# Fourteen zero products ahead of a tile's transposes instead of eight, and five behind them, in an attention decoder layer

**Profile.** One profiled execution on the slowest core, in us unless ns is written; L12 is line 12 of the kernel. 1 busy time (PEld: TensorE's weight loads), 2 busy tenths in 40 slices (PEclk: granted clock), 3 DMA queues, 4 the chain that ended last, 5 costly groups with the idle time before them and its releaser, 6 DMA issues.

```text
span 165.4 us, 4023 instructions; the slowest of 8 cores (163.0 to 165.4 us)
## 1 busy us (share of the span) xinstructions
PE 154.2 (93%) x1556; PEld 133.4 (81%) x1556; DVE 98.5 (60%) x228; ACT 109.0 (66%) x339; POOL 85.0 (51%) x76
## 2 busy tenths in 40 slices
PE   7699999899999998897889999999999999999993
PEld 7489766677777965555588899989999999999992
DVE  4376976357638958898756859376543342514352
ACT  3176776599745857696325990999958768785700
POOL 4269335686754523677250005980659376493900
PEclk9969999999999999999999999999999999999999
DMA  5899999800000006999992000000599993000001
GB/s 82 235 298 314 326 322 305 275 4 4 0 4 0 4 2 204 291 261 322 297 328 87 0 0 0 4 0 0 186 334 269 313 306 124 0 0 4 0 0 63
DMA packets 13842, 23.02 MB, mean 139 GB/s; under 512 B 768, under 2 KB 10880, under 8 KB 13696
## 3 DMA queue, kind: packets, MB, share of 16 engines
q1 hardware_dynamic: 13824, 22.77, 44.6%
HBM read 22.51 MB, written 0.26 MB: 138 GB/s over the span
## 4 chain that ended last, share of the span: by engine, by line
PE 64%; DVE 12%; ACT 10%; issue 4%; DMA 3%; DVEq 2%; POOL 2%; SPq 1%; POOLq 0%
PE banks L1565 13%; PE banks L113 9%; PE banks L114 8%; PE banks L115 8%; PE banks L1239 6%; PE banks L1299 4%; DMA queries<-in_queries 3%; PE banks L1165 3%; DVE neg_max L862 3%; ACT col_prob L714 3%; PE banks L1197 2%; PE banks L1328 2%; DVE w_split_hi L1081 1%; ACT row_exp L736 1%; ACT log L720 1%
## 5 line engine op out<-in xcount | busy, mean ns | idle before, releaser
L389 POOL TENSOR_TENSOR prob<-prob,rsum 128x512 f32<-128x512 f32 (+2 forms) x24 | 23.8, 1000 | 20.7 <-DVE rsum L869 16.5
L567 ACT ACTIVATE prob<-banks,neg_max 128x256 f32<-128x256 f32 (+1 forms) x64 | 26.1, 429 | 7.9 <-DVE neg_max L862 7.4
L501 POOL TENSOR_TENSOR w_split_lo<-early_w,w_split_hi 128x2048 fp32r<-128x2048 f32 x4 | 19.1, 4792 | 19.1 <-DVE w_split_hi L1081 13.9
L1087 DVE TENSOR_TENSOR hid_lo<-banks,hid_hi 128x512 fp32r<-128x512 f32 x16 | 11.1, 692 | 24.7 <-ACT hid_hi L774 24.7
L501 POOL TENSOR_TENSOR w_split_lo<-late_w,w_split_hi 128x2048 fp32r<-128x2048 f32 x4 | 18.3, 4582 | 13.2 <-ACT w_split_hi L779 13.2
L769 ACT ACTIVATE banks<-banks,lasting 128x128 f32<-128x128 f32 x64 | 17.9, 345 | 3.0 <-PE banks L1565 2.7
L113 PE MATMUL banks<-w_split_hi,hid_hi 128*128 128x256 f32 x64 | 18.7, 292 | 0.5 <-DVE hid_lo L1087 0.5
L862 DVE TENSOR_REDUCE neg_max<-banks 128x2 f32<-128x512 f32 (+1 forms) x24 | 15.5, 672 | 4.6 <-PE banks L1239 4.0
L115 PE MATMUL banks<-w_split_lo,hid_hi 128*128 128x256 f32 x64 | 18.1, 283 | 0.0
L114 PE MATMUL banks<-w_split_hi,hid_lo 128*128 128x256 f32 x64 | 18.1, 283 | 0.0
L1565 PE MATMUL banks<-inp,early_w 128*128 128x128 f32 x128 | 14.9, 275 | 0.0
(11 more groups left out here) (172 smaller groups left out, 390.8 us busy)
## 6 DMA issues: line engine op xcount, KB each, us to landing
early_w<-in_w SPq DMA_DIRECT2D x8, 1024.0 KB, 12.1
late_w<-in_w SPq DMA_DIRECT2D x8, 1024.0 KB, 15.3
slot_emb<-in_slot_embeds SPq DMA_DIRECT2D x1, 1024.0 KB, 14.0
b<-in_b SPq DMA_DIRECT2D x1, 1024.0 KB, 6.5
cross_kv<-in_cross_kv SPq DMA_DIRECT2D x1, 641.0 KB, 9.6
cross_q<-in_cross_q SPq DMA_DIRECT2D x1, 641.0 KB, 10.9
queries<-in_queries SPq DMA_DIRECT2D x1, 384.0 KB, 5.3
values<-in_values SPq DMA_DIRECT2D x1, 384.0 KB, 7.0
```

Source lines behind the costliest of these rows:

```text
L389: nc.gpsimd.tensor_tensor(rows, rows, along(rsum[:, g % ROWS, own], "p (s a) -> p s a", (P, own.stop - own.start, size), a=1), ALU.mult).t ...
L501: nc.gpsimd.tensor_tensor(part.lo[:], w2_of(e), part[:].hi_value(), ALU.subtract).then_inc(w2_lo, 1)
L567: m = nc.scalar.activation(prob[:, r, s * size:(s + 1) * size], score_bank(g)[:, s * size:(s + 1) * size], ACT.Exp, bias=neg_max[:, r, s:s ...
L1087: nc.vector.tensor_tensor(part.lo, hidden_bank(e, n), part.hi_value(), ALU.subtract).then_inc(h_lo, 1)
```

**Starting point.**

| what | value |
|---|---|
| time, median of 3 runs | 167.72 us |
| time, lowest and highest | 166.53, 168.01 us |
| span of the profiled execution, slowest core (core 1) | 165.4 us |
| spans of the eight cores | 163.0 to 165.4 us |
| mean granted clock of TensorE, die 0 and die 1 | 0.992, 0.989 |
| TensorE busy (core 1) | 154.2 us, 93% |
| granted clock from 66 to 68 us, cores 0, 1, 3, 6, 7 | 1.00 |
| granted clock from 66 to 68 us, cores 2, 4, 5 | 0.50 |
| granted clock from 8 to 12 us, cores 1, 4, 6 | 0.59, 0.61, 0.63 |
| granted clock from 8 to 12 us, cores 0, 2, 3, 5, 7 | 1.00 |

**Reference program.**

```python
x = x + attn(layernorm(x), relative positions)          # 16 heads of 16
q = layernorm(x) @ Wq.T + bq                            # second attention
k, v = ctx @ Wk.T + bk, ctx @ Wv.T + bv                 # 120 tokens
s = (q * 16 ** -0.5) @ k.T                              # by head
e = exp(s - max(s))
x = x + (e / (1 + sum(e))) @ v @ Wp.T + bp
n = rmsnorm(layernorm(x)); logits = n @ rmsnorm(slots).T      # 8 experts, 128 slots each
dispatch, combine = softmax(logits, tokens), softmax(logits, all slots)
x = x + combine @ (gelu((dispatch.T @ n) @ w1 + b1) @ w2 + b2)
```

**Patch.** In TensorE's list, `fill_wait` ahead of `normed_t(1)` issues 14 products of zeros where it issued 8, and a new `fill_wait` of 5 stands between `normed_t(1)` and `queries2(1)`. Nothing else differs.

```diff
             scores(18)
             scores(19)
             copied_probs(PAIRS)
-            fill_wait(8, bank[3])
+            fill_wait(14, bank[3])
             normed_t(1)
+            fill_wait(5, bank[3])
             queries2(1)
             transpose_prob(16)
             pe.wait_ge(q2_ready_dve, 1)
```

**After the run.** Change in run time: -0.57%.

| | kernel before | changed kernel |
|---|---|---|
| time, median of 10 runs | 167.63 us | 166.08 us |
| lowest, highest | 166.53, 168.08 us | 165.52, 167.14 us |
| span of the profiled execution, slowest core | 165.4 us | 164.3 us |

The ratio of the changed kernel to the one before is 0.9943, with a 95% interval of 0.9917 to 0.9969: faster by 0.6%, which is 0.3 to 0.8% or 0.5 to 1.4 us. The two medians stand 1.55 us apart, a little more than that interval allows; the ratio, which compares executions taken together, is the better number. Some executions of every kernel ran slow, most of them with a granted clock near 0.83 on cores of one die; the comparisons, and the counts of executions further down, leave these out.

The account below looks back on a forecast made before the run. VectorE and GpSimd, normalising the second token tile, set the pace where the change acts; the slowest core sets the time. A mean gain of 0.5 us gave 167.72 - 0.5 = 167.2 us, range 165.8 to 168.2 us.

Parts of the forecast that it names:

- The products cost nothing: Around the second tile's transposes: six more zero products fit ahead; five behind delay the queries by 0 to 0.1 us.
- The clock falls behind the two pauses and the products prevent it: Cores 2, 4 and 5 drop to 0.50 between 66 and 68 us; with the pauses filled, no core falls there.
- What a fall costs a core: From the queries through the scores, the low clock costs a core about 0.98 + 0.65 = 1.6 us.
- How often the slowest core pays it: At the kernel's end: nothing gained in the profiled execution, up to 1.6 us in others; mean gain 0.5 us.
- the cores with both falls: In executions at 168 us above all, the slowest core may have early loss and this one, losing up to 1.6 us.
- The way to end slower: Fillers delay transposes and queries on every core while an already late core's clock still falls: 0.1 us more, about 168.4 us.

**Why the prediction was right, and where its size was off.**

**The products cost nothing: right.** It was worked out that six more products ahead of the transposes would end just in time, and that five behind them could hold the queries up by 0 to 0.1 us. The transposes start 1.84 us after the first product of zeros in both kernels, and the queries 0.96 us after the transposes in both. The cost was 0. The 0.1 us came from counting the five products from the end of the transposes, 0.44 us after their start; in the trace of the changed kernel they start 0.19 us after it.

**The clock falls behind the two pauses and the products prevent it: right, and this is the main cause of the gain of 0.6%.** Before, TensorE stood idle for 0.73 us ahead of the transposes and 0.52 us ahead of the query products, and on three of eight cores the granted clock was 0.50 (1.2 GHz) from shortly after that for 3.4 us. With both pauses filled no core fell there in either profiled execution. Without any product of zeros there, the kernel took 1.0072 of the time before (interval 1.0030 to 1.0113), 1.2 us more, of which some 0.2 us may be no fall of the clock, since the transposes start later behind their data there, on cores that fell and on cores that did not; with the whole change 0.9943 (0.9917 to 0.9969), and 0.9939 in a second set of runs. Six more products ahead alone gave 0.9908 (0.9878 to 0.9939), five behind alone 0.9944 (0.9895 to 0.9993): either pause closed was enough, which the prediction had not looked at.

Some cores fall behind these pauses and others don't, and the pauses and products right before look the same on both. By the Trainium skill, page "TensorE: Matmul & The Clock Gate", section "Part 1: The HAM clock gate", the chip's activity monitor runs freely beside the kernel, so that the same kernel meets it at another point in each run. The runs are in line with it, though none shows the monitor itself: in one execution with no products of zeros there, core 4 fell and core 1 did not, behind pauses of 2.05 and 2.06 us.

**What a fall costs a core: about right.** Forecast from two cores' rows was 1.6 us. In the kernel before, cores with about two falls (this one and an early one, as a rule) have a median span 2.3 us over that of cores with none, and the early one alone makes it 0.8 us (164.2 against 163.4 us, by the 11 cores with a mean clock of 0.990 to 0.994). That leaves 1.5 us for the one behind the pauses. This split is rough, since an early fall can cost more: in the profiled execution core 1 had that one alone, with a mean clock of 0.988, and ended at 165.4 us. There the two cores with the late fall alone ended at 164.6 and 164.4 us and the three with none at 163.0 to 163.3 us, so 1.1 to 1.6 us earlier. Directly, in the kernel without products at this place: the step from the queries to the scores took 2.85 us on a core that fell and 1.53 us on one that did not, and the scores that follow 1.20 instead of 1.07 us, together 1.45 us.

**How often the slowest core pays it: the term that was sized too low.** The prediction took the mean gain as 0.5 us, since in the one profiled execution the slowest core, 1, had no fall here and core 4, which had two, stood 0.1 us behind it. The counts over many executions say more. In 13 of 27 executions of the kernel before the slowest core had a mean clock of 0.982 or less, and only in 1 of 27 was no long fall on record for it; with the change no core came to 0.982 or less in 18 executions of eight cores. The mean span of the slowest core went from 165.6 us to 164.4 and, in the second set, 164.6 us, so by 1.0 to 1.2 us. That is about double the forecast gain, though the intervals of the two ratios reach down to 0.5 us, and the measured 166.08 us lies 1.1 us under the forecast 167.2 us, inside the range of 165.8 to 168.2 us. The gain is smaller than the 1.5 us of one fall, because another core takes over as the slowest: one late for a fall between 8 and 12 us, or for a wait ahead of the changed code. In 13 of the 18 executions of the changed kernel the slowest core has a mean clock of 0.995 or more.

The forecast also looked for the cores with both falls in the executions at 168 us. In the second set of runs they were elsewhere: the 13 executions whose slowest core stood at 0.982 or less took 167.07 to 167.85 us, and in the four that took over 168 us the slowest core stood at 0.987 or 0.988. What made those four so late is open. One candidate is low clock that the record misses: in the kernel without products of zeros here a core with a recorded clock of 1.000 ended at 165.6 us, after early query products that took 3.40 instead of 2.0 us.

**The way to end slower did not come about**: it needed the products to delay the chain and a clock that fell all the same. Its price of 168.4 us was also not the sum of its terms, which is 167.72 + 0.1 + 1.6 = 169.4 us.

**What to carry to other kernels.**

Where TensorE waits for a chain over other engines, look at the granted clock behind the wait on every core, not only on the slowest: two pauses of 0.73 and 0.52 us, 0.44 us of work apart, cost three of eight cores about 1.5 us each. Products of zeros that end before the data arrive cost nothing and kept the clock here; closing one of two neighbouring pauses was enough. A mean clock near 1.00 does not prove that nothing was slow: compare the durations of like products on two cores too. The worth of such a repair is the mean over executions of what the slowest core pays, so count over many executions: a slowest core that happens to be free of the fall in one profile says little.

**What the runs showed of the hardware.**

- More pause did not mean a fall on every core. With TensorE idle for about 2.05 us and again for 0.52 us, three of eight cores fell in the profiled execution and five did not.
- A pause of 0.52 us behind an unbroken stretch of work (14 products of zeros, then the transposes) left all eight cores at 1.00, and so did one of 0.73 us with the second closed.
- The clock fell only once work had come back: on core 2 of the kernel before at about 65.23 us, 0.65 us into the query products, and it stayed at 1.2 GHz for some 3.4 us of unbroken work.
- Products of zeros held the granted clock in this kernel: over the 14 and the 5 of them, and behind them, every core of the changed kernel's profiled execution stayed at 1.00 up to 72 us.
- TensorE answered sooner after work on zeros than after a long pause: its transposes started 0.43 or 0.44 us after VectorE began the normalised tile with 8 or 14 products ahead, and 0.63 to 0.72 us after it with none. The cause is not shown.
- A recorded clock of 1.00 can stand over slow products: eight early query products took 3.40 us on one core at a recorded 1.00, and 1.9 to 2.0 us on others.
